# The end of image 0 ahead of image 1, and one more filler matmul ahead of the first statistics

### What does this kernel compute?

```python
x = x + window_attention(_gn(x))      # 12 heads of 8, windows of 64 pixels, softmax, 1x1 projections with bias
x = x + neighbour_attention(_gn(x))   # 8 heads of 16, softmax over the 3x3 neighbours of each pixel

def _gn(v, G=32, eps=1e-05):          # normalized over groups of 3 channels and all pixels
    g = v.reshape(B_, G, C_ // G, H_, W_)
    m = jnp.mean(g, axis=(2, 3, 4), keepdims=True)
    s = jnp.var(g, axis=(2, 3, 4), keepdims=True)
    return ((g - m) / jnp.sqrt(s + eps)).reshape(v.shape)

# neighbour attention, with q, k, v, out as 1x1 projections
dots = stack([einsum('bhdxy,bhdxy->bhxy', q, k_pad[..., i:i+H, j:j+W]) for i, j in offsets], -1) * SCALE
attn = softmax(dots, -1)
out = sum(attn[..., w] * v_pad[..., i:i+H, j:j+W] for w, (i, j) in enumerate(offsets))
return einsum('bchw,oc->bohw', out, Wo) + bo
```

### What does the change do?

Three lists are changed. ScalarE computes the exponentials of image 1's chunk 0 before it copies image 1's values. VectorE divides image 0 before it copies the last turned probabilities of image 1. TensorE weighs chunk 1 of image 0 before it transposes chunk 1 of image 1, and transposes and projects image 0's output in between image 1's steps. At the start eight fillers stand where seven stood.

```diff
@@ scalar
             exponentials1(0, 1)
+            exponentials1(1, 0)
             values1(1)
-            exponentials1(1, 0)
             exponentials1(1, 1)
@@ vector
             copy_turned1(0, 1)
+            divide1(0)
             copy_turned_last1()
-            divide1(0)
             divide1(1, 0)
@@ tensor
-            keep_awake(7, bank(1, 3))
+            keep_awake(8, bank(1, 3))
             pe.wait_ge(group_done, GROUP)
             gather_stats0()
...
             turn1(1, 0)
+            weigh1(0, 1)
             turn1(1, 1)
-            weigh1(0, 1)
             weigh1(1, 0)
+            turn_att1(0)
             weigh1(1, 1)
-            turn_att1(0)
+            project_out1(0)
             turn_att1(1, 0)
             turn_att1(1, 1)
-            project_out1(0)
             project_out1(1, 0)
             project_out1(1, 1)
```

### What did one profiled run look like?

One profiled execution on the slowest core, in us unless ns is written; L12 is line 12 of the kernel. 1 busy time (PEld: TensorE's weight loads), 2 busy tenths in 40 slices (PEclk: granted clock), 3 DMA queues, 4 the chain that ended last, 5 costly groups with the idle time before them and its releaser, 6 DMA issues.

```text
span 42.4 us, 1658 instructions; the slowest of 8 cores (40.5 to 42.4 us)
## 1 busy us (share of the span) xinstructions
PE 36.5 (86%) x697; PEld 25.6 (60%) x698; DVE 27.8 (66%) x88; ACT 18.4 (43%) x45; POOL 14.2 (33%) x45
## 2 busy tenths in 40 slices
PE   1997799999985998999989999999999989979100
PEld 1330435875774967985589386887666957939000
DVE  1657447357299999990686759659958991891700
ACT  0395950032369739464750222005954197435000
POOL 3884093999940000000001390325960047000000
PEclk9999999999999999999999999999999999999999
DMA  0180671000000000000000000000000000000051
GB/s 0 25 253 2 169 226 4 1 0 0 0 15 0 0 0 0 0 15 8 0 0 0 0 0 15 0 0 0 0 0 15 0 0 0 0 15 0 0 144 42
DMA packets 1254, 1.01 MB, mean 24 GB/s; under 512 B 384, under 2 KB 1248, under 8 KB 1248
## 3 DMA queue, kind: packets, MB, share of 16 engines
q1 hardware_dynamic: 992, 0.72, 6.6%
q10 hardware_dynamic: 256, 0.20, 1.4%
HBM read 0.72 MB, written 0.20 MB: 22 GB/s over the span
## 4 chain that ended last, share of the span: by engine, by line
PE 59%; DVE 22%; DMA 6%; issue 3%; ACT 3%; DVEq 1%
PE ps L644 52%; DVE top L494 6%; DMA xin<-in_x 6%; PE ps L791 4%; DVE att L554 2%; PE ps L724 2%; DVE qx L504 2%; DVE stats L451 2%; DVE y L562 2%; DVE top L531 2%; ACT v L384 1%; DVE qa L501 1%; DVE inv L552 1%; ACT p L388 1%; DVE x L521 1%
## 5 line engine op out<-in xcount | busy, mean ns | idle before, releaser
L644 PE MATMUL ps<-const-bfloat16-1.0 128*128 128x512 bf16 x15 | 6.6, 578 | 0.9 <-PEq L942 0.9
L274 POOL TENSOR_TENSOR rs<-mv,power 96x1 f32<-96x1 f32 x4 | 2.2, 550 | 14.5 <-DVE mv L467 14.5
L494 DVE TENSOR_REDUCE top<-ps 128x6 f32<-128x384 f32 x8 | 3.9, 551 | 0.8 <-PE ps L644 0.8
L644 PE MATMUL ps<-kx,q 32*32 32x120 f32 (+1 forms) x192 | 4.2, 289 | 0.0
L644 PEld LDWEIGHTS ps<-const-bfloat16-1.0 128*128 128x128 bf16 x16 | 2.1, 138 | 3.2 <-issue 3.0
L372 ACT ACTIVATE p<-ps 128x768 f32<-128x768 f32 x4 | 3.1, 809 | 1.6 <-PE ps L644 1.6
L289 POOL COPY vx<-v 60x512 f32<-60x512 f32 x4 | 2.5, 626 | 3.2 <-ACT v L384 3.1
L531 DVE TENSOR_REDUCE top<-ps 128x8 f32<-128x480 f32 x4 | 2.6, 652 | 1.5 <-PE ps L644 1.5
L644 PE MATMUL ps<-vx,p 128*64 128x18 f32 x96 | 3.5, 212 | 0.0
L644 PEld LDWEIGHTS ps<-vx,p 128*64 128x64 f32 x96 | 3.2, 137 | 0.4
L644 PEld LDWEIGHTS ps<-kx,q 32*32 32x32 f32 (+1 forms) x192 | 2.8, 112 | 0.9 <-issue 0.8
(11 more groups left out here) (90 smaller groups left out, 73.0 us busy)
## 6 DMA issues: line engine op xcount, KB each, us to landing
late_s<-in_late SPq DMA_DIRECT2D x1, 241.0 KB, 2.9
next_s<-in_next SPq DMA_DIRECT2D x1, 162.0 KB, 2.3
early_s<-in_early ACTq DMA_DIRECT2D x1, 98.0 KB, 2.4
xin<-in_x ACTq DMA_DIRECT2D x1, 96.0 KB, 2.7
xin<-in_x SPq DMA_DIRECT2D x1, 96.0 KB, 2.5
out_dram<-y SPq DMA_DIRECT2D x1, 96.0 KB, 1.7
out_dram<-y SPq DMA_DIRECT2D x2, 48.0 KB, 1.7
hot_s<-in_hot SPq DMA_DIRECT2D x1, 4.0 KB, 2.5
```

The costliest lines, as they stand in the source:

```text
L274: pool.tensor_tensor(rs[layer][i][:, :], mv[layer][i][:, 1:2], power[:, :], ALU.pow).then_inc(rstd[layer][i], 1)
L494: ins = dve.tensor_reduce(top0[:, i, pw, w, :, D0:SLOTS * HEAD_ROWS:HEAD_ROWS], s, AX.X, ALU.max)
L644: return pe.matmul(out_, lhsT, rhs, start=start, stop=stop)
```

### How fast was the old version?

| | us |
|---|---|
| time, median of 3 runs | 44.31 (44.17 to 44.45) |
| time of the profiled execution | 44.32 |
| its span, core 0, the slowest | 42.4 |
| spans of cores 1 to 7 | 40.6, 40.6, 40.5, 40.6, 40.6, 40.7, 40.6 |
| TensorE matmul busy, core 0 | 36.5 (86%) |
| VectorE busy | 27.8 (66%) |
| ScalarE busy | 18.4 (43%) |
| GpSimd busy | 14.2 (33%) |

### What was predicted before the run?

The late TensorE clock rise on one core was taken to set the time. 44.3 - 1.8 (late rise removed) + 0.2 (a core still a little late) - 0.2 (new end) = 42.5 us, range 41.9 to 43.7.

### Faster or slower?

Run time went down by 4.0%.

The changed kernel takes 42.47 us (median of 4 runs, 42.43 to 42.49) against 44.24 us (43.93 to 44.45): the ratio is 0.9604, with a 95% interval of 0.9545 to 0.9664. All executions are counted in this document, the long ones too, since they are long by single late cores on either die, while the mean granted clock of every core stays at 0.98 or more.

A forecast was written before the change was run, and what follows sets the result against it.

The forecast's parts named there:

- The late clock rise on one core sets the time: Start, TensorE: core 0 rises to 2.4 GHz only near 10 us, its span 42.4 against 40.5 to 40.7 us, costing 1.8 us.
- The gap ahead of the gathering decides: Start, TensorE idle 0.53 us before the gathering matmuls: the gap alone doesn't decide the late rise; where it falls seems to matter.
- Taking back 1.8 us less 0.2 for a core that rises a little late: Start: with nearly unbroken work from 0.86 us the slow core rises several microseconds earlier; 1.8 us gained, less 0.2 us.
- The eighth filler delays nothing: Start, TensorE: the eighth filler fills 0.43 of the 0.53 us that the engine waits for the apart statistics.
- The new order of the end gains 0.2 us through work that comes sooner: End: earlier exponentials and division, against weighing of image 0 and the last weighing that wait for copies; 0.2 us net gain.
- exponentials in ScalarE's idle time: End: image 1's first-chunk exponentials go into ScalarE's 1.47 us idle ahead of the value copy; transposes about 0.3 us sooner.
- the row of three: End, VectorE: three divisions in a row from 36.59 us; image 0's was to leave it, moving ahead of the last copy.

### Why was the prediction right, and where one step of it failed?

The prediction was 42.5 us, and 42.47 us was measured. A core is called late here when its TensorE clock rises so late that its span is at least 0.7 us above the others of the same execution.

**The late clock rise on one core sets the time, so that taking it away brings most of the gain: right, and the main cause.** Before, core 0 ran its gathering at half pace (0.51 against 0.33 us) and its fillers in 2.33 against 1.26 us, reached 2.4 GHz only near 10 us, and had a span of 42.4 us where the others had 40.5 to 40.7. With the eighth filler alone, and the old order of the end, the kernel took 42.71 us against 44.36 us on the same chip, and none of its 32 spans was above 40.9 us. In 27 further executions of the kernel before, 46 of 216 cores were late (41.6 to 42.6 us), and only five executions had no late core; these five took 42.60 to 42.78 us, the time of the kernel with the eighth filler. So the filler makes no work shorter. It removes the chance that a core is late, and among eight cores that chance came true in 22 executions of 27.

**The gap ahead of the gathering decides, by its place and length: right.** With six fillers ahead (a gap of 0.7 to 1.0 us) 24 of 32 cores were late; with seven (about 0.2 to 0.7 us) 11 of 32 under the new order of the end, and 46 of 216 in the kernel before; with eight none of 176, over all kernels that had eight (in the profiled executions of the change and of the filler alone the gap was mostly gone, and 0.44 us at most, on cores that had risen before it). With the added filler behind the gathering instead, so that the gap stayed open, 8 of 32 cores were late and the time was 43.70 us. How much filler is spent matters less than where. Whether it is the closed gap or the added work ahead of the gathering that counts was not separated.

The prediction said that the gap doesn't decide alone, since a core with 0.54 us of it rose early, and that its place in time seems to matter. That holds: in one execution before, the core with a gap of 0.54 us rose early and one with 0.53 us did not (a third, with 0.60 us, had risen ahead of its gap: its seven fillers took 3.10 us in place of 3.14). The Trainium skill, page "TensorE: Matmul & The Clock Gate", section "What's actually happening", says that the monitor behind this clock runs on freely and isn't reset when a kernel starts, so that the moment of the rise varies, by 500 ns either way. The traces agree that it varies, but by more: with fillers that all start at 0.86 us, it came between 3.5 and 6.8 us on the on-time cores and between 7.9 and 10.3 us on the late ones.

**Taking back 1.8 us less 0.2 for a core that rises a little late: right.** Core 5 after rose only near 6.3 us and began its keys at 6.69 us, where core 3 after, risen at the gathering, began at 6.51 us. That is the 0.2 us, measured as 0.18. It is so little because behind the gathering TensorE only burns fillers while VectorE normalizes. The eighth filler alone brought 1.65 us (44.36 - 42.71) on one chip, where 1.6 had been summed up. The 1.8 us itself came from one execution; late cores lay some 1.0 to 2.0 us behind (41.6 to 42.6 us against 40.6), and it is the latest of eight that counts.

**The eighth filler delays nothing: right.** After, the gathering starts at 4.30 to 4.48 us on the eight cores, before at 4.40 to 4.56.

**The new order of the end gains 0.2 us through work that comes sooner: this step failed in its mechanism, and that its size fits is luck.** It was argued that exponentials in ScalarE's idle time bring the transposes of image 1's first chunk 0.3 us sooner, and that image 0's division leaves the row of three. Both came true. On core 3 those transposes start at 32.80 against 33.01 us, and counted from the last subtraction ahead of them, which ran 0.07 us later, they come 0.28 us sooner. But the gain was lost on the way: the transposes of the second chunk now stand behind the weighing of image 0, the last division ended 0.26 us later, and the last residual at the same 38.1 us. Counted from that subtraction, the last residual comes 0.07 us sooner on three cores and 0.13 to 0.19 us later on the other five, where the weighing took 0.66 to 0.72 us in place of 0.47.

What gained was a step that the prediction didn't have, the three output stores. The first and largest is issued at 36.93 in place of 37.62 us on core 3, and the other two then no longer stand behind it. The last store is issued 0.03 us behind its residual, where it had waited 0.35 us, and lands in 1.54 in place of 1.64 us. That makes 0.43 us from the last residual to the end (2.39 against 1.96 us), and between 0.2 and 0.5 us with the work ahead of it. The on-time cores ended at 39.9 to 40.5 us with the new order and seven fillers, against 40.2 to 40.8 before. In time, the eighth filler alone gave 42.71 us and the whole change 42.47 us, timed apart: 0.24 us.

Issue and landing go together. With eight fillers and the old order, moving the last store to ScalarE's idle queue took the wait away, but the store then took 1.96 us to land, and the stretch from the last residual to the end stayed the same (2.38 against 2.39 us). With the new order the same queue landed it in 1.54 us. The Trainium skill, page "DMA: Bandwidth & Descriptors", section "Issuing engines are not separate DMA queues", says that transfers issued by different engines share the same DMA engines and interleave; that the other queue brought no earlier landing (1.96 against 1.65 us) agrees. How much of it is sharing of the engines and how much the completion in memory stays open.

### What carries over to other kernels?

Where the slowest of several cores is measured, read the start of every core, not the mean: a single core whose TensorE clock rises late can be the whole difference. An idle gap of half a microsecond in TensorE's opening work is worth filling if the filler ends before the data come, and the filler has to stand in the gap: behind the matmuls that follow the gap, the same filler left 8 of 32 cores late. At the end of a kernel, let the largest store go early, for stores that were ready together paid twice here, 0.33 us in issue and 0.1 us in landing, and another queue for the last one only moved the cost from issue to landing.

### What did the runs show of the hardware that wasn't expected?

The granted clock of the profile doesn't show the slow start. This is the view by stretches of core 0 before, from 4.5 to 8.5 us (PE, PEld, DVE, ACT and POOL busy, then the clock):

```profile
4.50:6.50 2.00, 1.96 (x6) 0.93 (x7) 0.83 (x4) 1.37 (x5) 1.08 (x2) 1.00 0.81 211
6.50:8.50 2.00, 2.00 (x6) 1.52 (x5) 0.98 (x4) 0.00 (x0) 1.32 (x3) 1.00 0.02 1
```

and core 5 before:

```profile
6.50:8.50 2.00, 1.93 (x9) 1.53 (x9) 1.60 (x4) 0.38 (x1) 1.50 (x3) 1.00 0.15 35
```

Both read 1.00, while the same key pair took 1.06 us on one and 0.67 us on the other. In these views the durations and the count of matmuls in the stretch (6 against 9) tell the level. The clock records of a core's trace begin only at the rise (at 9.93 us on core 0 before), and the time ahead of them is counted as full speed. In turn the mean clock of 0.985 on a core after cost it nothing: core 7 at 0.985 had the same 40.4 us as core 6 at 1.000. Its granted clock read 1.00 up to 39 us and 0.55 behind, and its last matmul had ended at 38.03 us.

The lateness isn't one fixed step: with six fillers the late cores' spans went from 40.9 to 42.1 us, the rise falling anywhere from about 8 to 10 us. But there are two bunches of rises. Over the 64 cores of all eight profiled kernels the first clock record begins between 3.5 and 6.8 us on 51 cores and between 7.9 and 10.3 us on the 13 late ones, and nowhere in between. A rise in the first bunch costs little, since the key projections wait for VectorE until about 6.5 us; a core that misses it runs them at half pace.

And one store of 48 KB landed in 1.5 us or in 2.0 us from the same queue, the longer time where the three stores started within 0.5 us and the shorter where they started within 1.2 us.
